# A linear-attention block with routed experts: the second tile's query scaling on ScalarE and GpSimd alone, under new program orders

### What does this kernel compute?

```python
x = x + conv(sign(batchnorm(groupnorm(x))), sign(W) * scale)     # binarized convolution
t = tokens(x)                                                    # 32 x 3136 x 32

# attention on layernorm(t): 16 heads of 32
q = elu(x @ wq_w.T + wq_b) + 1.0
k = elu(x @ wk_w.T + wk_b) + 1.0
q_cos, q_sin = (q * cos, q * sin)
k_cos, k_sin = (k * cos, k * sin)
kv_cos = einsum('bshx,bshz->bhxz', k_cos, v)
kv_sin = einsum('bshx,bshz->bhxz', k_sin, v)
qkv = einsum('bshx,bhxz->bshz', q_cos, kv_cos) + einsum('bshx,bhxz->bshz', q_sin, kv_sin)
denom = 1.0 / (einsum('bshd,bhd->bsh', q_cos, k_cos.sum(axis=1))
               + einsum('bshd,bhd->bsh', q_sin, k_sin.sum(axis=1)) + 1e-05)
t = t + (qkv * denom[..., None]).reshape(b, s, h * d) @ dense_w.T + dense_b

# experts on layernorm(t)
p = softmax(x @ router_w + router_b)
top_p, top_i = top_k(p, 2); top_p = top_p / sum(top_p)
t = t + sum over the two of top_p * (x @ expert_w[e] + expert_b[e])
```

### Which lines change?

For tile 1 (of 0 to 6) chunks 0 and 1 are scaled in the way of chunks 2 and 3: the list of `R` has six tiles and that of `RP` eight units, (tile, half) = (0,1), (1,1), (1,0), (2,1), ... (6,1). In the router, the sum 1 + exp(difference) of the two chosen logits is made by ScalarE in place of VectorE, so `route_step` counts 12 and not 13 steps an image. All times in `ORDER` are new, for all five engines. The order tables are cut to the lines that the text speaks of.

```diff
@@ -30,6 +30,10 @@
 HPC = HEADS // CH
 PITCH = PR + 2
 HALF = (4, 3)
+BOTH = (1,)
+R_TILES = [j for j in range(TILES) if j not in BOTH]
+RP_UNITS = [(j, h) for j in range(TILES) for h in ((1, 0) if j in BOTH else (1,))]
+NR, NP = len(R_TILES), len(RP_UNITS)
 COL = [(0, 4 * PT), (4 * PT, 7 * PT)]
 HW4 = G * PT
 HALFW = HW4 // 2
@@ ORDER
     "tensor": {
-        "R": [10.047, 12.698, 14.371, 15.365, 17.686, 19.330, 21.534],
-        "RP": [10.037, 10.696, 14.397, 15.314, 17.781, 18.716, 19.892],
-        "Q": [-0.500, 0.636, 2.858, 3.362, 4.123, 4.615, 5.561, 6.352, 7.613, 8.386, 9.414, 9.829, 11.079, 11.354],
-        "K": [-7.899, -6.399, -4.345, -3.694, -2.731, -2.267, -1.014, -0.406, 0.722, 2.164, 2.464, 3.046, 4.752],
-        "ZU": [30.078, 30.448],
-        "NM": [11.659, 16.198, 17.549, 18.468, 20.026, 20.938, 23.435],
-        "ZT": [-10.421, -10.373],
-        "LG": [32.718],
...
+        "ZU": [27.948, 28.059],
+        "RP": [9.558, 10.909, 12.579, 14.318, 14.652, 17.148, 18.441, 19.212],
+        "R": [9.562, 9.753, 14.360, 16.911, 17.574, 19.866],
+        "K": [-7.733, -6.364, -5.400, -4.119, -2.570, -2.084, -1.519, -1.000, 0.410, 0.510, 1.237, 1.823, 3.582],
+        "Q": [0.463, 1.140, 1.655, 1.696, 3.295, 3.905, 4.643, 5.068, 6.147, 7.893, 8.591, 8.725, 10.949, 12.171],
+        "ZT": [-14.579, -13.124],
+        "NM": [12.011, 15.501, 16.063, 17.481, 18.924, 19.471, 22.697],
+        "LG": [29.693],
...
     "vector": {
-        "R": [11.195, 13.058, 13.869, 14.990, 17.059, 18.789, 21.117],
-        "ZU": [29.477, 29.678],
-        "LG": [31.993],
-        "RT": [33.205, 33.402, 33.870, 34.576, 34.754, 35.332],
...
+        "ZU": [28.837, 28.995],
+        "R": [10.368, 10.515, 15.292, 18.470, 20.053, 21.579],
+        "LG": [31.549],
+        "RT": [32.004, 32.733, 33.002, 34.445, 34.529, 34.947],
...
     "scalar": {
-        "RP": [9.550, 10.526, 13.954, 14.741, 16.566, 17.757, 19.751],
...
+        "RP": [9.543, 10.154, 12.852, 13.272, 14.302, 18.604, 19.214, 20.927],
...
     "gpsimd": {
-        "F": [43.115, 44.033, 46.026, 47.335, 48.673, 49.626, 51.552],
-        "RP": [17.835, 19.338, 20.399, 23.348, 23.795, 24.239, 26.040],
-        "RF": [38.053, 39.705],
-        "PN2": [33.892],
-        "PN1": [-7.102],
...
+        "PN1": [-13.905],
+        "PN2": [28.181],
+        "RP": [12.422, 13.648, 14.645, 14.805, 18.641, 20.148, 20.367, 21.453],
+        "F": [36.472, 36.643, 38.523, 40.209, 41.564, 42.672, 43.937],
+        "RF": [31.930, 32.778],
...
@@ -279,6 +283,7 @@
         conv_scale, conv_sum, conv_bias, conv_scale2 = (small[:, k:k + 1] for k in range(3, 7))
         minus_one, den_eps, bn_inv, bn_half = (small[:, k:k + 1] for k in range(7, 11))
         bn_gain = small[:, 11:12]
+        one = small[:, 14:15]
         three_half = small[:, 13:14]
         bin_a = sb("bin_a", [128, B])
         bin_thr = sb("bin_thr", [128, B])
@@ -435,7 +440,7 @@
                 eng.wait_ge(s, v)
 
 
-        READ = {"K": (k_made, KS), "R": (qr_made, 7), "RP": (r_copied, 7), "Q": (q_made, 14), "G": (g_made, 2),
+        READ = {"K": (k_made, KS), "R": (qr_made, NR), "RP": (r_copied, NP), "Q": (q_made, 14), "G": (g_made, 2),
                 "LG": (logits_kept, 1), "F": (prod_made, 7), "XC": (xc_made[0], 1), "ZT": (zlow_made[0], 2), "ZU": (zlow_made[1], 2),
                 "XT": (xres_made, 2), "CV": (t1_made, 2), "DN": (dcs_made, 2), "SU": (den_made, 2),
                 "NM": (numer_made, 7), "T2": (t2_made, 4)}
@@ -642,7 +647,8 @@
                                        dcs[:, HALFW * c:HALFW * (c + 1)], start=True, stop=True)
                     mm.then_inc(misc_full, 1)
                 elif kind in ("R", "RP"):
-                    j, k0 = n, 2 if kind == "RP" else 0
+                    j, half = RP_UNITS[n] if kind == "RP" else (R_TILES[n], 0)
+                    k0 = 2 * half
                     pe.wait_ge(r_made, m.at(2, 1 + j // 4))
                     pe.wait_ge(r_rows_made, m.at(2, 1 + j // 4))
                     for k in range(2):
@@ -651,8 +657,8 @@
                                        start=True, stop=True)
                     mm.then_inc(ring_full, 1)
                 elif kind == "NM":
-                    pe.wait_ge(qr_made, m.at(7, n + 1))
-                    pe.wait_ge(qp_made, m.at(7, n + 1))
+                    wait(pe, qr_made, m.at(NR, len([j for j in R_TILES if j <= n])))
+                    pe.wait_ge(qp_made, m.at(NP, len([j for j, _ in RP_UNITS if j <= n])))
                     for c in range(CH):
                         for v in range(2):
                             rhs = qbuf[:, c, n, :].rearrange("p (a v t) -> p a v t", a=2, v=2)[:, :, v, :]
@@ -761,7 +767,7 @@
                     act.wait_ge(den_made, m.at(2, n + 1))
                     act.activation(resid, den_in, ACT.Ln).then_inc(log_made, 1)
                     act.wait_ge(log_made, m.at(2, n + 1))
-                    wait(act, qr_made, m.at(7, -3 if n == 0 else 0))
+                    wait(act, qr_made, m.at(NR, -len([j for j in R_TILES if j >= 4]) if n == 0 else 0))
                     act.activation(r_high[:, :], resid, ACT.Exp, scale=-1.0).then_inc(rhigh_made, 1)
                 elif kind == "SQ":
                     act.wait_ge(resid_made, m.at(2, n + 1))
@@ -782,7 +788,7 @@
                     last.then_inc(r_rows_made, 1)
                 elif kind == "RP":
                     act.wait_ge(ring_full, no + 1)
-                    wait(act, qp_made, m.at(7, n))
+                    wait(act, qp_made, m.at(NP, n))
                     act.activation(spread_r[:, :, :], o[:, :, 0:HW4], ACT.Copy).then_inc(r_copied, 1)
                 elif kind == "T2":
                     act.wait_ge(misc_full, no + 1)
@@ -806,11 +812,13 @@
                     act.wait_ge(t1_made, m.at(2, 2))
                     act.activation(t1b[:, :], t1[:, m.par, :], ACT.Identity, bias=dense_b).then_inc(t1b_made, 1)
                 elif kind == "LG":
-                    act.wait_ge(route_step, m.at(13, 2))
+                    act.wait_ge(route_step, m.at(12, 2))
                     act.activation(route[:, 0, :], o[0:PT, 0, 0:SLOTS * EXPERTS], ACT.Copy).then_inc(logits_kept, 1)
                 elif kind == "RT":
-                    act.wait_ge(route_step, m.at(13, 10))
+                    act.wait_ge(route_step, m.at(12, 10))
                     act.activation(rmax[:, 3, :], rmax[:, 2, :], ACT.Exp).then_inc(ratio_made, 1)
+                    act.wait_ge(ratio_made, m.at(2, 1))
+                    act.activation(rmax[:, 4, :], rmax[:, 3, :], ACT.Identity, bias=one[0:PT, :]).then_inc(ratio_made, 1)
 
             walk(act, "scalar", step)
 
@@ -867,8 +875,10 @@
                                                        tabk[:, k, w].unsqueeze(2).to_broadcast([128, c, C]), ALU.mult)
                     last.then_inc(xcs_made, 1)
                 elif kind == "RP":
-                    pool.wait_ge(r_copied, m.at(7, n + 1))
-                    nc.gpsimd.tensor_tensor(qbuf[:, 2:4, n, :], spread_r[:, :, :], qbuf[:, 2:4, n, :], ALU.mult)\
+                    j, half = RP_UNITS[n]
+                    q = qbuf[:, 2 * half:2 * half + 2, j, :]
+                    pool.wait_ge(r_copied, m.at(NP, n + 1))
+                    nc.gpsimd.tensor_tensor(q, spread_r[:, :, :], q, ALU.mult)\
                         .then_inc(qp_made, 1)
                 elif kind == "T2":
                     pool.wait_ge(t2_made, m.at(4, n + 1))
@@ -889,13 +899,13 @@
                                             resid.unsqueeze(1).to_broadcast(both),
                                             r_high[:, :].unsqueeze(1).to_broadcast(both), ALU.mult).then_inc(r_made, 1)
                 elif kind == "RF":
-                    pool.wait_ge(route_step, m.at(13, 2 if n == 0 else 7))
+                    pool.wait_ge(route_step, m.at(12, 2 if n == 0 else 7))
                     hot = route[:, 1 + n, :]
                     nc.gpsimd.tensor_tensor(hot, hot, first[:, :], ALU.mult).then_inc(hot_ranked, 1)
                 elif kind == "GT":
                     shape = [PT, SLOTS, EXPERTS]
                     hot1, hot2 = (route[:, k, :].rearrange("p (s e) -> p s e", e=EXPERTS) for k in (1, 2))
-                    pool.wait_ge(route_step, m.at(13, 13))
+                    pool.wait_ge(route_step, m.at(12, 12))
                     wait(pool, prod_made, m.at(7))
                     nc.gpsimd.tensor_tensor(hot1, hot1, rmax[:, 5, :].unsqueeze(2).to_broadcast(shape), ALU.mult)\
                         .then_inc(gate_step, 1)
@@ -938,6 +948,7 @@
             v = nc.vector
             v.memset(minus_one, -1.0)
             v.memset(den_eps, DEN_EPS * SHIFT)
+            v.memset(one, 1.0)
             v.memset(three_half, 1.5)
             v.memset(nat[:, :, :], 1.0)
             v.memset(xkt[:, KT - 1:KT, :], 0.0)
@@ -1068,7 +1079,8 @@
                     v.tensor_tensor(dcs[q, :], o[q, 0:HW4], tabd[q, h, :], ALU.mult).then_inc(dcs_made, 1)
```

(65 more changed lines are left out.)

### What does the profiler show before the change?

The page is one execution under the profiler, slowest core; times in us unless marked ns, Lnnn a source line. Parts: engine busy times, 40 slices in busy tenths (PEclk is TensorE's granted clock), DMA queues, the critical chain, the costliest instruction groups (busy, mean ns, idle before and its releaser), DMA issues.

```text
span 2368.9 us, 44809 instructions
## 1 busy us (share of the span) xinstructions
PE 2199.1 (93%) x15620; PEld 1101.4 (46%) x15620; DVE 1943.0 (82%) x2631; ACT 1612.5 (68%) x3077; POOL 1654.6 (70%) x1809
## 2 busy tenths in 40 slices
PE   5379999999999999999999999999999999999972
PEld 5224444444544444444444444444444444444441
DVE  6257888988888889888888888888888988888853
ACT  0167777777777777777777777777777777777730
POOL 0314577777877787778777777787777777877786
PEclk7589999999999999999999999999999999999985
DMA  9633332333343333234433233334432334333111
GB/s 237 130 51 45 66 62 54 48 56 73 73 73 73 64 59 49 48 72 73 73 70 61 52 49 59 73 73 73 71 61 53 52 55 73 73 66 62 29 28 34
DMA packets 485709, 156.62 MB, mean 66 GB/s; under 512 B 438688, under 2 KB 472336, under 8 KB 485360
## 3 DMA queue, kind: packets, MB, share of 16 engines
q1 hardware_dynamic: 485488, 153.75, 34.8%
HBM read 95.41 MB, written 51.38 MB: 62 GB/s over the span
## 4 chain that ended last, share of the span: by engine, by line
PE 61%; POOL 16%; DVE 6%; DMA 5%; ACT 5%; issue 4%; SPq 2%; POOLq 0%; ACTq 0%; DVEq 0%
PE ps L607 14%; PE ps L659 9%; PE ps L650 7%; PE ps L596 6%; PE ps L624 4%; PE ps L633 4%; POOL prod L915 3%; ACT ebuf L737 2%; PE ps L672 2%; DVE kbuf L1051 2%; PE ps L579 2%; PE ps L670 2%; PE ps L684 2%; PE ps L574 2%; PE ps L678 2%
## 5 line engine op out<-in xcount | busy, mean ns | idle before, releaser
L742 ACT ACTIVATE ebuf<-ps,small 128x896 f32<-128x896 f32 x448 | 450.6, 1006 | 251.7 <-PE ps L624 223.8
L1057 DVE SCALAR_TENSOR_TENSOR qbuf<-ps,ebuf 128x896 f32<-128x896 f32 x448 | 487.0, 1087 | 100.8 <-ACT ebuf L742 98.0
L1051 DVE SCALAR_TENSOR_TENSOR kbuf<-ps,ebuf 128x1024 f32<-128x1024 f32 (+1 forms) x416 | 490.4, 1179 | 93.6 <-ACT ebuf L737 75.8
L871 POOL TENSOR_TENSOR qbuf<-spread_r,qbuf 128x896 f32<-128x896 f32 x224 | 469.2, 2095 | 65.6 <-ACT spread_r L786 63.2
L737 ACT ACTIVATE ebuf<-ps,small 128x1024 f32<-128x1024 f32 (+1 forms) x416 | 449.4, 1080 | 86.8 <-PE ps L596 68.5
L607 PE MATMUL ps<-kbuf,xcs 128*64 128x512 f32 (+1 forms) x1600 | 440.7, 620 | 5.8 <-DVE kbuf L1051 3.6
L659 PE MATMUL ps<-qbuf,gmat 128*64 128x224 f32 x3584 | 389.5, 359 | 4.2 <-DVE pbuf L1077 2.7
L659 PEld LDWEIGHTS ps<-qbuf,gmat 128*64 128x64 f32 x3584 | 238.3, 137 | 158.5 <-issue 74.5
L1133 DVE TENSOR_TENSOR prod<-ps,gate 112x1024 f32<-112x1024 f32 x224 | 272.7, 1218 | 26.0 <-POOL ffn L921 15.7
L915 POOL TENSOR_TENSOR prod<-prod 112x512 f32<-112x512 f32 x224 | 285.2, 1273 | 3.4 <-DVE prod L1133 3.4
L1071 DVE TENSOR_TENSOR qbuf<-ps,qbuf 128x896 f32<-128x896 f32 x224 | 243.3, 1086 | 35.9 <-PE ps L650 32.6
(11 more groups left out here) (141 smaller groups left out, 3200.3 us busy)
## 6 DMA issues: line engine op xcount, KB each, us to landing
z<-zd SPq DMA_DIRECT2D x256, 196.0 KB, 3.9
zd<-zhl SPq DMA_DIRECT2D x64, 392.0 KB, 4.1
qbuf<-in_x SPq DMA_DIRECT2D x16, 784.0 KB, 9.3
xt<-in_x SPq DMA_DIRECT2D x256, 49.0 KB
xd<-xn SPq DMA_DIRECT2D x128, 98.0 KB, 2.9
out<-ffn SPq DMA_DIRECT2D x256, 49.0 KB
xkt<-xd SPq DMA_DIRECT2D x32, 384.0 KB, 6.3
shifted<-nat SPq DMA_DIRECT2D x128, 52.6 KB, 5.1
```

The costliest lines, as they stand in the source:

```text
L742: act.activation(ebuf[:, 1, 0:2 * G * PT].rearrange("p (a b) -> p a b", a=2), o[:, :, 0:G * PT], ACT.Exp, bias=minus_one).then_inc(qexp_ma ...
L871: nc.gpsimd.tensor_tensor(qbuf[:, 2:4, n, :], spread_r[:, :, :], qbuf[:, 2:4, n, :], ALU.mult)\
L1051: v.scalar_tensor_tensor(kbuf[0:w, m.at(KS, n) % 2, 0:DH * c].rearrange("p (a b) -> p a b", a=c), o[0:w, 0:c, :], 1.0, ebuf[0:w, 0, 0:DH * ...
L1057: v.scalar_tensor_tensor(qbuf[:, k0:k0 + 2, j, :], o[:, :, 0:G * PT], 1.0, ebuf[:, 1, 0:2 * G * PT].rearrange("p (a b) -> p a b", a=2), AL ...
```

### How fast was the old version?

| | |
|---|---|
| time, median of 3 | 2362.27 us (2354.52 to 2367.23) |
| the profiled execution: its time, its span | 2370.66 us, 2368.9 us |
| TensorE (PE) busy | 2199.1 us, 93% of the span |
| VectorE (DVE) busy | 1943.0 us, 82% |
| ScalarE (ACT) busy | 1612.5 us, 68% |
| GpSimd (POOL) busy | 1654.6 us, 70% |
| chain that ended last, by engine | PE 61%, POOL 16%, DVE 6%, DMA 5%, ACT 5% |
| TensorE's mean granted clock | 0.957 of full speed |

### What did the forecast say?

TensorE stood nearest the bound, with TensorE and VectorE both close to full; half of the moved product's 35 us, 17 us, off 2362 us gave 2345 us, 8 times in 10 between 2312 and 2378.

### Did it help?

Run time stayed within half a per cent, down by 0.42%.

The changed kernel takes 2352.5 us (median of 17, 2349.97 to 2358.33) where the kernel before takes 2362.3 (median of 17, 2352.24 to 2368.31). The ratio is 0.9958, 95% interval 0.9945 to 0.9972: faster by 0.42%. The profiled execution of the changed kernel has a span of 2350.7 us (before: 2368.9).

A forecast was written before the change was run, and what follows sets the result against it.

The forecast's parts named there:

- Half of the product of 1.09 us comes back.: VectorE's product moved to GpSimd: 35 us over 32 images if VectorE sets the pace, nothing if TensorE; half taken, 17 us.
- VectorE falls from 58.9 to 57.8 us in 68.: VectorE's busy time per 68 us stretch, claimed to fall from 58.9 to 57.8 us by losing one product of 1.09 us.
- The new orders bring no gain of their own.: New program orders on the engines: claimed to leave the same work, so they were given no gain.
- A shorter way from the second `ZU` transposes (which make z2's data) to the router's matmuls may add a wait.: TensorE, z2's DRAM round trip: ten ring rounds for eleven, 0.46 us wait already; up to 38 us, ending about 2385 us.
- The one `spread_r` has room for an eighth round.: ScalarE's copy to the single buffer and GpSimd's product: eight rounds of 0.91 and 2.10 us take 24 us, so they fit.

### Why the prediction held, and which of its steps did not

The forecast was 2345 us with a range of 2312 to 2378; measured were 2352.5 us, 0.42% below the 2362.3 us before. The direction and the range held. The likeliest outcome by the forecast was a gain of more than 0.5% (0.54); what came is a gain within 0.5%, which had 0.25. The reason given for the gain was wrong: that the time came near was luck, as two effects that the forecast didn't have, of some -40 and +30 us, left -10.

**The main cause.** The new program orders made the gain, not the moved work. They let the two round trips through DRAM end before TensorE needs their data, and they would allow a shorter image besides; a collision that the same orders bring in (a VectorE subtraction of 28 elements a row is held up behind a GpSimd product) takes most of it back. In medians:

- kernel before: 2362.3 us
- the old orders, with loads that don't wait for their own image's store and read the first image's data: 2339.7 us. The waits, with the lower clock that followed some of them, cost about 22 us.
- the new orders with the old split of tile 1 and the small difference taken early: 2320.3 us; with the new split 2322.2 us. The new orders without the collision are 40 us below the kernel before.
- the new orders as written, with the collision: 2352.5 us with the new split, and 2352.5 us with the old one. The collision costs 30 us.

The router's sum was on ScalarE in all runs with the new orders. It is 0.17 us an image on VectorE, and its share wasn't measured apart.

**"Half of the product of 1.09 us comes back."** This is the step that failed: nothing comes back. The new orders with and without the moved product both took 2352.5 us, and without the collision 2322.2 and 2320.3 us. In the old orders, once the round trips were out of the way, cutting the product from 1.09 to 0.28 us left an image at 66.6 us (2342.3 us against 2339.7; the other columns stayed unscaled). VectorE was 87% busy, but around this product it had room, its idle time in front of it ended by TensorE. High busy time of two engines was read as shared pace; the periods show that this instruction was not on the path.

**"VectorE falls from 58.9 to 57.8 us in 68."** It rose to 60.2, mostly because more images fit into 68 us; an image kept VectorE busy for 59.1 us before and 59.2 after, where 1.09 us less was forecast. The prediction added up moved instructions at their old durations, and one that wasn't moved changed its own: the subtraction of 112x28 elements, 0.18 us before, took 2.08 us in every image, since in the new orders it starts 0.27 us behind a GpSimd product of 2.3 us and ends when that ends. Ahead of it, where GpSimd waits for VectorE, it took 0.19 us, and an image 65.6 us in place of 66.7. Of the 1.9 us that VectorE lost 1.0 reached the end, by way of a ring slot freed late, for which TensorE waited 0.86 us an image. The Trainium skill, page "SBUF — State Buffer", section "Who interferes with whom", says that a VectorE instruction with two SBUF inputs takes its second input through the read interface that it shares with GpSimd, and that of two instructions that contend for it, VectorE's and GpSimd's, the later one blocks until the earlier is done; both inputs of the subtraction lie in SBUF, and the trace agrees, with 2.08 us against 0.18. The reduction that followed it, with one input, took 0.41 us while GpSimd's product ran, where the difference was early, and the page has that too.

**"The new orders bring no gain of their own."** Wrong: they bring it, but for what the router's sum may give. The kernel before took 66.6 us for its best images and up to 69.1 for others, over 27 images 25.5 us more than the changed kernel in the profiled executions. In eight of these images TensorE came late to the router's matmuls, 28 of 8 columns each, in seven by a wait of 0.2 to 0.7 us for z2; behind these and further short ones its clock fell to 1.2 GHz for 3.4 us, and the images took 68.5 to 69.1 us. Longer waits, 0.4 to 1.3 us in nine images, but ahead of matmuls of 512 columns, weren't followed by a lower clock. In the changed kernel, and in the old orders without the wait for the store, no steady stretch ran at the lower clock. The Trainium skill, page "TensorE: Matmul & The Clock Gate", section "Part 1: The HAM clock gate (the "warmup" mystery)", states that the clock follows how busy TensorE has been of late; the trace agrees so far as the drop to 1.2 GHz came only where a late transfer and short matmuls met, in 8 of 27 images. Whether the short matmuls alone would do it wasn't tried.

**"A shorter way from the second `ZU` transposes (which make z2's data) to the router's matmuls may add a wait."** The distance did shrink, from some 13 to some 12 us, but the wait vanished. The step took the distance between two TensorE steps for the time that the transfer has; what counts is when SyncE's queue gets to the store and how soon the store lands. It also rested on the 0.46 us of one image; from 600 to 2000 us the router's matmuls waited in 8 of 21 images. Four other stores stand in front of the store of `zhl`, with which z2's round trip begins, in both kernels. Before, GpSimd had their data 1.4 us ahead of the data of `zhl`, so that this store began 0.8 to 2.3 us late, and its loads 3.1 to 4.5 us behind it. Now their data is there 6.7 us ahead, the store begins at once, its loads mostly 2.4 us later, and the matmuls come 7.6 us after the start of the loads (before 6.1, in an image where they waited).

**"The one `spread_r` has room for an eighth round."** It held for the new orders: ScalarE's waits for GpSimd there were 26.9 us over 21 images (17.4 before), and the kernel with the eighth round was as fast as without. It isn't a matter of the sum alone: put at another place, in the old orders, the eighth round made ScalarE wait 5.6 us an image for the buffer, and the kernel took 2527.4 us.

**Open.** The emptying of the pipeline, from the start of the 28th steady image on, is about 8 us longer than before, 261.8 against 253.9 us. Nearly all of it lies in the last four periods, which take 66.1, 64.2, 58.9 and 42.5 us (before 66.1, 62.2, 54.3 and 41.4); the cause is not known. Why 66.6 us is the pace of the old orders and 65.65 that of the new ones without the collision wasn't isolated either: TensorE is busy in 1395 of 1400 us in the latter, which makes its own work the likeliest bound, but that was not tested. In the old orders without the transfer waits it is busy in 1384, and one wait is left that the new orders don't have, 13.8 us in 21 images for ScalarE's copy of `rs`: 0.66 us an image, which may be the larger part of the 0.95 us between the two paces.

### What carries over to other kernels?

An instruction is worth its duration only if it stands on the path: before work is moved off a busy engine, look at what ended its idle time at that instruction, and price it by making it narrow (0.8 us less of it moved nothing here). A reordering is worth reading by two things that no count of moved work shows: which transfers now end in time, seen in the spread of the image periods, and which small two-input VectorE instructions now start inside a long GpSimd one. If an instruction of 28 elements takes 2 us, look at what GpSimd ran at that moment; put ahead, where GpSimd waited for VectorE, it took 0.19 us here.

### What did the runs show of the hardware that was not expected?

- A VectorE subtraction of 112x28 float32 elements with both inputs in SBUF took 0.18 us alone and 2.08 us when it began 0.27 us behind a GpSimd product of 128x896 elements that reads SBUF. It was so in all 28 images from 300 to 2200 us, and it ended 0.05 us behind the product each time. Moving this one instruction gave 30 us of 2352.
- The other way round the price was small: the GpSimd product took 2.30 us in place of 2.09 when it began 0.04 us behind the start of a VectorE instruction of 0.39 us with both inputs in SBUF.
- A wait of TensorE of only 0.2 to 0.7 us, with 28 matmuls of 8 columns and a dozen of 66 and 132 columns behind it, was in seven images followed by 3.4 us at 1.2 GHz, though TensorE counted as busy in 13.63 of the 14 us. In the other steady images, with the same matmuls up to 0.2 us late, 2.4 GHz was kept in all but one, and so it was behind waits of 0.4 to 1.3 us in front of matmuls of 512 columns.
- The steady images of the changed kernel, in which no transfer is late, are alike to 0.1 us (66.6 and 66.7 us, with one of 66.9); the irregular spread of the periods before went with late transfers. A spread alone doesn't prove them: with the eighth round misplaced the periods ran from 72.0 to 73.6 us too, in a cycle of four images, with no wait of TensorE for a transfer.
